# First-layer attention scores of four heads at once, one in each 32-row quarter of the array

## The chip, the cores and the metric

The kernel runs on one core of one Trainium2 chip. Its time is the device time of one execution in microseconds (us), and the smaller is the better. The engines are TensorE (PE in the profile, PEld for its weight loads), VectorE (DVE), ScalarE (ACT), GpSimd (POOL) and SyncE (SP), which issues transfers here.

## What is computed

The reference is a stack of two layers on x of 8 x 256 x 256 (batch, sequence, features). Each layer is a gated cross attention followed by a gated feed-forward part:

```python
x = x + tanh(g_xattn[0]) * xattn0(layernorm(x), ctx)     # 16 heads of 16, block mask
x = x + tanh(g_ffn[0])   * moe(layernorm(x))             # 8 experts, top 2
x = x + tanh(g_xattn[1]) * xattn1(layernorm(x), ctx)     # 16 heads of 64, no mask
x = x + tanh(g_ffn[1])   * lora_ffn(layernorm(x))
```

The first attention is where the change lies:

```python
q = (query @ Wq + bq).reshape(b, s, 16, 16)       # k and v alike
scores = einsum('bqhd,bkhd->bhqk', q, k) / sqrt(16)
mask = pos[None, :] < (pos // 64 + 1)[:, None] * 64
attn = softmax(where(mask, scores, -1e9))
out = einsum('bhqk,bkhd->bqhd', attn, v).reshape(b, s, d) @ Wo + bo
```

A query sees the keys up to the end of its own chunk of 64. So queries 0 to 127 need at most 128 keys, and queries 128 to 255 all 256.

## The kernel before

`build` runs three phases one after another: `phase_a` (first attention and routing), `phase_b` (experts) and `phase_c` (second layer). Only the first is touched. Each engine has its own program, all of them loop over the 8 batches, and in a batch over 16 slots, one for each head. What doesn't belong to a head is a job that is bound to a slot by a table written by hand, `SCHED_A`: the projections "qk0", "qk1", "v0", "v1" and the transposed input "xT" go through PSUM bank 6 (family "proj"). The work on the batch before ("rT", "bc0", "bc1", "wo0", "wo1", "x2T", "rt", "rank") goes through bank 7 (family "post"). `fill` is TensorE's side of a job and `consume` that of ScalarE or VectorE. The tables `DVE_A` and the slot numbers in GpSimd's `batch` place the other small steps: "stats" and "normalise" for the next batch, "expert_rows" and "second_choice" for the one before. Each engine works off its instructions in order, and semaphores tie the engines together.

One slot s of a batch is, engine by engine:

- TensorE: `scores` of head s into one of four score banks (`S_BANK[s % 4]`), `turn` (three 128 x 128 transposes of the probabilities of head s - 3 into the one bank `T_BANK`), the jobs of the slot, and in each fourth slot `values` of four heads, into `O_BANK`.
- VectorE: two maxima of head s, the copy of the transposed head s - 3 out of `T_BANK` into `pT`, then the slot's jobs.
- ScalarE: the exponentials of head s with their sums (L508, two of them), the masked copy of q for head s + 4, then the slot's jobs and, in each fourth slot, the copy of the output to `oT`.

A head has 16 features, and heads lie at 16 h of the 128 partitions of their half. As matmuls use all 128 rows, `masked_q` (L488) makes for each head a copy of q in which the other seven heads' rows are zero. `scores` (L873, L874) then multiplies this copy by all of k, in four products for a head: 128 queries by 64 keys, 64 by 64, 128 by 192 and 64 by 64. The 64 x 64 corners that the mask hides are set to -1e9 once, at the start. `turn` needs `pT_taken` of the head before it, since `T_BANK` is a single bank. In the second layer the maxima are taken at L1621.

The transfer of the next batch's context into `cT` is issued on SyncE's queue, behind the expert weights (L312, L313) in batch 0, once "v1" is done.

Of the kernel before, what the change touches and what calls it, by code (L numbers as in the profile page):

```python
# [85 lines left out]
DVE_A = {"stats": 2, "normalise": 4, "expert_rows": 9, "second_choice": 12}  # L86
# [75 lines left out]
def build(nc, x, ctxT, g_x, g_f, Wq0, bq0, Wk0, bk0, Wv0, bv0, Wo0, bo0, nscale, w_routerT, w_upT, w_downT,  # L162
          Wq1, Wkv1, Wo1, bo1, wiT, bi, woT, bo3, loraAT, loraB, gate_wT, gate_b, out):
    with ExitStack() as whole:
        whole.enter_context(nc.allow_non_contiguous_dma(reason="small vectors onto partitions"))
        sem = lambda name: whole.enter_context(nc.semaphore(name))
        keep = lambda name, shape, dt=F32: whole.enter_context(nc.sbuf_tensor(name, shape, dt))
        bank = [whole.enter_context(nc.psum_tensor(f"bank{i}", [P, 512], F32)) for i in range(8)]
        rows_in = nc.dram_tensor("rows_in", [ROWS_IN, D], F32, kind="Internal").ap()
        rows_out = nc.dram_tensor("rows_out", [ROWS_OUT, D], F32, kind="Internal").ap()  # L170

        x_all = keep("x_all", [P, NT, D])
        ident = keep("ident", [P, P])
# [13 lines left out]

        moe_loaded = sem("moe_loaded")
        pads_done = sem("pads_done")
        scattered = sem("scattered")  # L190
        tables_done = sem("tables_done")
        mixes_done = sem("mixes_done")

        w1_loaded = sem("w1_loaded")
        with ExitStack() as experts:
            w_up = experts.enter_context(nc.sbuf_tensor("w_up", [P, E * DC * 2 * HID], F32))
            w_dn = experts.enter_context(nc.sbuf_tensor("w_dn", [P, E * HC * D], F32))
            tab, tab2 = (experts.enter_context(nc.sbuf_tensor(n, [P, 40 * E], F32)) for n in ("tab", "tab2"))
            small = experts.enter_context(nc.sbuf_tensor("small", [P, 160], F32))
            w_up_v = w_up[:].rearrange("p (e c h) -> p e c h", e=E, c=DC)  # L200
            w_dn_v = w_dn[:].rearrange("p (e c h) -> p e c h", e=E, c=HC)
            phase_a(nc, locals())
            phase_b(nc, locals())
        phase_c(nc, locals())


def phase_a(nc, v):
# [4 lines left out]
    rows_in = v["rows_in"]  # L212
    moe_loaded, pads_done, scattered, tables_done, mixes_done = (v[k] for k in (
        "moe_loaded", "pads_done", "scattered", "tables_done", "mixes_done"))
    with ExitStack() as ctx:
# [6 lines left out]
        bqk = sb("bqk0", [P, 2, DC])  # L222
        wr = sb("wr", [P, DC, E])
        crow = sb("crow0", [P, D])
        head_mask = sb("head_mask", [P, E])
        sel = sb("sel0", [3 * NH, G0, P], F32R)
# [6 lines left out]
        qT = sb("qT0", [P, DC, S])  # L233
        kT = sb("kT0", [P, DC, S])
        qz = sb("qz", [P, 8, S])
        V = sb("V0", [P, TT, NH, SLOT0])
        prob = sb("prob0", [P, 4, 384])
        pT = sb("pT0", [P, NPT, 384])
        nmax = sb("nmax0", [P, 4, TT])
# [41 lines left out]
        qz_ready, rinv_ready = sem("qz_ready"), sem("rinv_ready")  # L281
# [50 lines left out]
        def _(pool):  # L332
# [76 lines left out]
            def batch(b, post, front):  # L409
                for s in range(NH):  # L410
# [4 lines left out]
                    if s == 6 and post:  # L415
                        post_root(b - 1)
                    if s == 9 and post:
# [21 lines left out]
        def _(act):  # L439
# [14 lines left out]
            def consume(f, job, bt):  # L454
# [28 lines left out]
            def masked_q(h, b):  # L483


                if h % 8 == 0:
                    fam["proj"].wait_taken(act, f"qk{h // 8}", b)
                act.mul(qz[:, h % 8, :], qT[:, h // 8, :], head_mask[:, h % 8:h % 8 + 1]).then_inc(qz_ready, 1)  # L488

            act.wait_ge(w_loaded, 96)  # L490
            for job in ("xT", "qk0"):
                consume(fam["proj"], job, 0)
            act.wait_ge(consts_done, CONSTS)
            for h in range(4):
                masked_q(h, 0)
            consume(fam["proj"], "v0", 0)

            def batch(b, post, front, heads=True):
                for s in range(NH):
                    H = b * NH + s  # L500
                    if heads:
# [4 lines left out]
                        act.wait_ge(nmax_ready, H + 1)  # L506
                        for t, (c0, c1) in enumerate(((0, P), (P, 3 * P))):
                            ins = act.activation(prob[:, s % 4, c0:c1], S_BANK[s % 4][:, c0:c1], ACT.Exp,  # L508
                                                 bias=nmax[:, s % 4, t:t + 1], accum_out=den[:, t, s:s + 1])
                        ins.then_inc(probs_ready, 1)  # L510
                    if heads and s < NH - 4:
                        masked_q(s + 4, b)
                    if front and s >= NH - 4:
                        masked_q(s + 4 - NH, b + 1)
                    for f, job, bt in due(SCHED_A, s, b, post, heads, front):
                        consume(fam[f], job, bt)
                    if s % G0 == G0 - 1 and (s >= 4 and heads or s < 4 and later(b)):
                        g = (s - 4) % NH // G0
                        act.wait_ge(out_ready, b * G0 + (s - 4) // G0 + 1)
                        if later(b) and s >= 4:  # L520
# [13 lines left out]
        def _(dve):  # L534
# [134 lines left out]
            dve.wait_ge(consts_done, CONSTS)  # L669
            dve.wait_ge(tables_done, 1)  # L670
# [7 lines left out]
            def batch(b, post, front, heads=True):  # L678
                for s in range(NH):
                    H = b * NH + s  # L680
                    if heads:
                        dve.wait_ge(scores_ready, H + 1)
                        sc = S_BANK[s % 4]
                        dve.tensor_reduce(nmax[:, s % 4, 0:1], sc[:, 0:P], AX.X, ALU.max, negate=True)  # L684
                        dve.tensor_reduce(nmax[:, s % 4, 1:2], sc[:, P:3 * P], AX.X, ALU.max,  # L685
                                          negate=True).then_inc(nmax_ready, 1)
                    if s >= 3 and heads or s < 3 and later(b):
                        dve.wait_ge(pT_ready, H - 2)
                        hb = (s - 3) % NPT
                        if later(b) or s - 3 >= NPT:  # L690

                            dve.wait_ge(out_ready, b * G0 + (s - 3) // G0 - 1)
# [85 lines left out]
        def _(pe):  # L778
# [71 lines left out]
            def turn(b, s):  # L850

                pe.wait_ge(probs_ready, b * NH + s - 2)
                if later(b) or s >= 4:
                    pe.wait_ge(pT_taken, b * NH + s - 3)
                o, p = T_BANK, prob[:, (s - 3) % 4, :]
# [4 lines left out]
            def scores(b, s):  # L860
                H = b * NH + s
                c = s // 8
                if s % 8 == 0:
                    fam["proj"].wait_taken(pe, f"qk{c}", b)
                pe.wait_ge(qz_ready, H + 1)
                if later(b) or s >= 4:
                    pe.wait_ge(probs_ready, H - 3)
                q, k, o = qz[:, s % 8, :], kT[:, c, :], S_BANK[s % 4]


                for t, (o0, o1) in enumerate(((0, P), (P, 3 * P))):
                    keys, q0 = o1 - o0, t * P
                    mm(o[:, o0:o1 - CHUNK], q[:, q0:q0 + P], k[:, 0:keys - CHUNK], start=True, stop=True)  # L873
                    ins = mm(o[CHUNK:P, o1 - CHUNK:o1], q[:, q0 + CHUNK:q0 + P], k[:, keys - CHUNK:keys], start=True, stop=True)  # L874
                ins.then_inc(scores_ready, 1)

            def values(b, s):
                g = (s - 4) % NH // G0
                G = b * G0 + (s - 4) // G0
                pe.wait_ge(pT_taken, b * NH + s - 3)  # L880
                if later(b) or g >= 1:
                    pe.wait_ge(out_taken, G)
                if g % 2 == 0:
                    fam["proj"].wait_taken(pe, f"v{g // 2}", b)
# [9 lines left out]
            def batch(b, post, front, heads=True):  # L894
                for s in range(NH):
                    if heads:
                        scores(b, s)
                    if s >= 3 and heads or s < 3 and later(b):
# [3 lines left out]
                    if s % G0 == G0 - 1 and (s >= 4 and heads or s < 4 and later(b)):  # L902
                        values(b, s)
# [920 lines left out]
def laid_out(i):  # L1824

    t = lambda a, *axes: np.ascontiguousarray(np.transpose(np.asarray(a), axes or None))
    n = lambda a: np.ascontiguousarray(np.asarray(a))
    return dict(
        x=n(i["x"]), ctxT=t(i["ctx_1024"], 0, 2, 1), g_x=n(i["g_xattn"]), g_f=n(i["g_ffn"]),
        Wq0=n(i["L0_xattn_Wq"]), bq0=n(i["L0_xattn_bq"]), Wk0=n(i["L0_xattn_Wk"]), bk0=n(i["L0_xattn_bk"]),  # L1830
        Wv0=n(i["L0_xattn_Wv"]), bv0=n(i["L0_xattn_bv"]), Wo0=n(i["L0_xattn_Wo"]), bo0=n(i["L0_xattn_bo"]),
# [20 lines left out]
```

## Time and profile before

| | us |
|---|---|
| median of 3 runs (lowest, highest) | 1350.17 (1349.87, 1353.01) |
| span of the profiled execution | 1351.6 |
| TensorE busy | 1245.9 |
| VectorE busy | 741.2 |
| ScalarE busy | 530.9 |
| GpSimd busy | 164.4 |

The profile is of one execution. For the profiled execution the span from the first to the last instruction is what is given, and it lies 1.4 us above the median of the runs. Matmuls are pipelined: in a timeline the time from one row's start to the next row's start is what a step takes, and a row's own length contains the tail that lies under the next. An "x" is a count of instructions. In brackets stands how long the engine was idle before a row, and what released it. The granted clock is the share of 2.4 GHz that TensorE was given.

### The profile page before, as it was taken

What the parts mean: (1) busy time and instruction counts of PE and PEld (TensorE: products, weight loads), DVE (VectorE), ACT (ScalarE), POOL (GpSimd) and SP (SyncE); (2) the same over time, 40 slices, a digit from 0 to 9 for tenths busy, and PEclk for the clock granted to TensorE, in tenths of its full rate; (3) what the DMA queues carried; (4) which work ended last, traced back from release to release, by engine and by line L of the source; (5) the groups of instructions that cost most, each with busy time, mean ns of one, the idle gap of its engine ahead of it and who ended that gap; (6) DMA issues with size and microseconds to landing.
All of it is one profiled execution on the core that took longest, in us unless ns stands there. A gap on an engine that the chain in (4) does not pass through costs nothing. (4 is left out here: it accounts for less than half of the span.)

```text
span 1351.6 us, 24512 instructions
## 1 busy us (share of the span) xinstructions
PE 1245.9 (92%) x7722; PEld 946.9 (70%) x7723; DVE 741.2 (55%) x1817; ACT 530.9 (39%) x1721; POOL 164.4 (12%) x244
## 2 busy tenths in 40 slices
PE   3899999999955999999399999999999999999996
PEld 3677777777732666666277878888788887888775
DVE  2466666666633222222466676675666757666654
ACT  2555655565501222222254343343434434343322
POOL 2011222222120000000431200100101000000000
PEclk9899999999967999999789999999999999999998
DMA  8600000000004111111410000100000000000000
GB/s 268 223 9 24 16 12 19 23 18 21 1 16 141 47 43 46 43 47 43 163 40 24 9 16 1 32 0 0 31 0 31 0 8 23 0 8 1 9 1 16
DMA packets 38863, 49.80 MB, mean 37 GB/s; under 512 B 6528, under 2 KB 33536, under 8 KB 38816
## 3 DMA queue, kind: packets, MB, share of 16 engines
q1 hardware_dynamic: 34352, 40.28, 9.1%
q0 software_dynamic: 3120, 8.52, 1.9%
q10 hardware_dynamic: 1344, 0.40, 0.1%
q8 instruction: 27, 0.44, 0.1%
q14 instruction: 20, 0.16, 0.0%
HBM read 36.60 MB, written 12.58 MB: 36 GB/s over the span
## 5 line engine op out<-in xcount | busy, mean ns | idle before, releaser
L1378 ACT ACTIVATE prob<-bank,nmax 128x256 f32<-128x256 f32 x256 | 119.2, 471 | 205.6 <-DVE nmax L1621 205.6
L508 ACT ACTIVATE prob<-bank,nmax 128x128 f32<-128x128 f32 (+1 forms) x256 | 105.6, 418 | 129.4 <-DVE nmax L685 129.3
L1058 PE MATMUL bank<-w_up,xgT 128*128 x312 | 142.6, 600 | 0.8 <-ACT xgT L1004 0.8
L873 PE MATMUL bank<-kT,qz 128*128 128x64 f32 (+1 forms) x512 | 124.9, 326 | 0.0
L1621 DVE TENSOR_REDUCE nmax<-bank 128x2 f32<-128x512 f32 x128 | 88.0, 687 | 40.4 <-PE bank L1681 37.6
L1031 DVE TENSOR_TENSOR hh<-bank,sg 128x512 f32<-128x512 f32 x39 | 27.0, 692 | 140.3 <-ACT sg L1010 140.3
L1058 PEld LDWEIGHTS bank<-w_up,xgT 128*128 128x128 f32 x312 | 57.0, 193 | 58.6 <-issue 58.6
L684 DVE TENSOR_REDUCE nmax<-bank 128x1 f32<-128x128 f32 x128 | 37.0, 289 | 102.1 <-PE bank L874 101.7
L873 PEld LDWEIGHTS bank<-kT,qz 128*128 128x128 f32 x512 | 78.2, 190 | 17.5 <-issue 6.0
L1627 DVE COPY wv<-bank 128x512 f32<-128x512 f32 x128 | 87.1, 680 | 1.1 <-PE bank L1766 1.1
L1681 PE MATMUL bank<-qk_hi 64*128 64x256 f32 x256 | 84.5, 330 | 1.0 <-DVE qk_lo L1533 1.0
L1766 PE MATMUL bank<-ident,prob 128*128 128x128 f32 x512 | 84.2, 287 | 0.4 <-DVE wv L1627 0.4
L874 PE MATMUL bank<-kT,qz 128*64 128x64 f32 x512 | 84.4, 247 | 0.0
L1010 ACT ACTIVATE sg<-bank 128x512 f32<-128x512 f32 x39 | 23.3, 598 | 137.0 <-PE bank L1058 137.0
L1533 DVE TENSOR_TENSOR qk_lo<-bank,qk_hi 128x512 fp32r<-128x512 f32 x64 | 44.3, 692 | 58.7 <-ACT qk_hi L1336 57.6
L874 PEld LDWEIGHTS bank<-kT,qz 128*64 128x64 f32 x512 | 49.1, 135 | 37.7 <-issue 29.0
L1070 PE MATMUL bank<-w_dn,hT 128*128 x312 | 73.9, 380 | 0.9 <-DVE hT L1038 0.9
L1681 PEld LDWEIGHTS bank<-qk_hi 64*128 64x128 f32 x256 | 47.2, 184 | 37.4 <-issue 32.3
L693 DVE COPY pT<-bank 128x384 f32<-128x384 f32 x128 | 70.3, 549 | 3.0 <-PE bank L858 3.0
L1681 PE MATMUL bank<-qk_hi,qk_lo 64*128 64x256 f32 x256 | 71.2, 278 | 0.0
L1681 PE MATMUL bank<-qk_lo,qk_hi 64*128 64x256 f32 x256 | 70.8, 276 | 0.0
L1789 PE MATMUL bank<-wv,V 128*64 128x256 f32 x512 | 69.5, 392 | 0.0
(296 smaller groups left out, 2926.6 us busy)
## 6 DMA issues: line engine op xcount, KB each, us to landing
w_up<-w_upT SPq DMA_DIRECT2D x8, 1024.0 KB, 14.2
xg<-rows_in SPq DMA_DIRECT2D x39, 128.0 KB, 2.0
rows_out<-yy SPq DMA_DIRECT2D x39, 128.0 KB, 1.7
w_dn<-w_downT SPq DMA_DIRECT2D x8, 512.0 KB, 12.2
cT<-ctxT SPq DMA_DIRECT2D x8, 256.0 KB, 2.7
cT_raw<-ctxT SPq DMA_DIRECT2D x8, 256.0 KB, 2.8
out<-ob SPq DMA_DIRECT2D x8, 256.0 KB, 2.2
x_all<-x SPq DMA_DIRECT2D x1, 1792.0 KB, 12.2
```

The costliest lines, as they stand in the source:

```text
L508: ins = act.activation(prob[:, s % 4, c0:c1], S_BANK[s % 4][:, c0:c1], ACT.Exp, bias=nmax[:, s % 4, t:t + 1], accum_out=den[:, t, s:s + 1])
L693: dve.tensor_copy(pT[:, hb, :], T_BANK[:, 0:384]).then_inc(pT_taken, 1)
L873: mm(o[:, o0:o1 - CHUNK], q[:, q0:q0 + P], k[:, 0:keys - CHUNK], start=True, stop=True)
L874: ins = mm(o[CHUNK:P, o1 - CHUNK:o1], q[:, q0 + CHUNK:q0 + P], k[:, keys - CHUNK:keys], start=True, stop=True)
L1058: ins = pe.matmul(o[:], xgT[:, u, c * P:c * P + P], w_up[:, bass.ds(e * (DC * 2 * HID) + (c * 2 * HID + half * HID), HID)], start=c == 0, ...
L1070: ins = pe.matmul(Y_BANK[:, 0:D], hT[:, u, c * P:c * P + P], w_dn[:, bass.ds(e * (HC * D) + c * D, D)], start=c == 0, stop=c == HC - 1)
L1378: ins = act.activation(prob[:, s % 4, t * S:t * S + S], S_BANK[s % 2][:, t * S:t * S + S], ACT.Exp, bias=nmax[:, s % 4, t:t + 1], accum_ou ...
L1621: dve.tensor_reduce(nmax[:, s % 4, :], S_BANK[s % 2][:].rearrange("p (t k) -> p t k", t=TT), AX.X, ALU.max, negate=True).then_inc(nmax_rea ...
L1627: dve.tensor_copy(pT[:, (s - 2) % NPT1, :], T_BANK[:]).then_inc(pT_taken, 1)
L1681: ins = mm(o, lhs, rhs, start=n == 0, stop=n == len(passes) - 1)
L1766: ins = pe.transpose(o[:, kt * S + t * P:kt * S + t * P + P], p[:, t * S + kt * P:t * S + kt * P + P], ident[:])
L1789: ins = mm(O_BANK[HD1 * j:HD1 * j + HD1, 0:S], V[:, g // 2 % 2, kt, g % 2 * P + HD1 * j:g % 2 * P + HD1 * j + HD1], pT[:, (2 * g + j) % NP ...
```

## The change

- k stays as it is. Of q two copies are made for each half of 8 heads, straight from PSUM on ScalarE: in copy a the rows of the heads with h % 2 = a are kept and scaled, and all others are zero. Each 32-row quarter of a half then holds one head of copy a. The masks come from two small VectorE operations at the start, and `masked_q` goes.
- Heads go in groups of four: group g takes the heads of one copy, one in each quarter. `scores(b, g)` makes 16 products of 32 rows by 64 queries: for each of two query tiles and each half of it, four products, one per head, each into the head's own bank. The weights Wv, bv and Wo are put into the heads' new order ahead of the launch.
- The next group's scores wait for the probabilities of all four heads (`probs_ready`).
- VectorE makes four maxima for a group, each over two banks at once, in the first slot of the group. `scores_ready` counts groups and `nmax_ready` pairs of heads.
- ScalarE makes the exponentials of two heads in each of the first two slots of a group, and none in the other two.
- `turn` of a slot is that of head s - 4 in place of s - 3, and `values` comes a slot later, in slots 0, 4, 8 and 12, ahead of `turn`. `prob` has 8 buffers in place of 4.
- Slots of jobs move: "bc0" 4 to 5, "x2T" 10 to 11, "rt" 12 to 13, "rank" 14 to 15, "expert_rows" 9 to 10, "second_choice" 12 to 14, and on GpSimd `post_root` 6 to 8 and `post_skip` 9 to 11.

```diff
-SCHED_A = [(1, "proj", "qk1", 0), (5, "proj", "v1", 0), (7, "proj", "xT", 1), (10, "proj", "qk0", 1),
-           (13, "proj", "v0", 1), (3, "post", "rT", -1), (4, "post", "bc0", -1), (5, "post", "bc1", -1),
-           (6, "post", "wo0", -1), (7, "post", "wo1", -1), (10, "post", "x2T", -1), (12, "post", "rt", -1),
-           (14, "post", "rank", -1)]
+           (13, "proj", "v0", 1), (3, "post", "rT", -1), (5, "post", "bc0", -1), (5, "post", "bc1", -1),
+           (6, "post", "wo0", -1), (7, "post", "wo1", -1), (11, "post", "x2T", -1), (13, "post", "rt", -1),
+           (15, "post", "rank", -1)]
...
-DVE_A = {"stats": 2, "normalise": 4, "expert_rows": 9, "second_choice": 12}
+DVE_A = {"stats": 2, "normalise": 4, "expert_rows": 10, "second_choice": 14}
...
-        bank = [whole.enter_context(nc.psum_tensor(f"bank{i}", [P, 512], F32)) for i in range(8)]
+        heads_bank = whole.enter_context(nc.psum_tensor("heads_bank", [P, 4, 512], F32))
+        bank = [heads_bank[:, i, :] for i in range(4)]
+        bank += [whole.enter_context(nc.psum_tensor(f"bank{i}", [P, 512], F32)) for i in range(4, 8)]
...
-                        act.wait_ge(qz_ready, bt * NH - 8 + 8 * c)
-                        act.wait_ge(scores_ready, bt * NH - 8 + 8 * c)
-                    act.activation(qT[:, c, :], r[:, 0:S], ACT.Identity, bias=bqk[:, 0, c:c + 1])
+                        act.wait_ge(scores_ready, bt * G0 - 2 + 2 * c)
+                    for a in range(2):
+                        act.activation(qz[:, c, a, :], r[:, 0:S], ACT.Identity, bias=bqm[:, c, a:a + 1],
+                                       scale=turn_mask[:, a:a + 1])
...
-                    if heads and s < NH - 4:
-                        masked_q(s + 4, b)
+                        if s % G0 < 2:
+                            act.wait_ge(nmax_ready, M + 1 + s % G0)
+                            for h in (s + s % G0, s + s % G0 + 1):
+                                weigh(h, 0)
+                                weigh(h, 1).then_inc(probs_ready, 1)
...
+                    if heads and s % G0 == 0:
+                        nm = nmax[:, s // G0 % 2]
+                        dve.wait_ge(scores_ready, b * G0 + s // G0 + 1)
+                        for j in (0, 2):
+                            dve.tensor_reduce(nm[:, 0, j:j + 2], heads_bank[:, j:j + 2, 0:P], AX.X, ALU.max, negate=True)
+                            dve.tensor_reduce(nm[:, 1, j:j + 2], heads_bank[:, j:j + 2, P:3 * P], AX.X, ALU.max,
+                                              negate=True).then_inc(nmax_ready, 1)
...
+            def scores(b, g):
+
+                c, a = g // 2, g % 2
+                if a == 0:
                     fam["proj"].wait_taken(pe, f"qk{c}", b)
+                if later(b) or g >= 1:
+                    pe.wait_ge(probs_ready, b * NH + g * G0)
                 for t, (o0, o1) in enumerate(((0, P), (P, 3 * P))):
+                    for n in range(2):
+                        seen, q0 = o1 - o0 - CHUNK + n * CHUNK, t * P + n * CHUNK
+                        for j in range(G0):
+                            rows = slice(SLOT0 * j, SLOT0 * j + SLOT0)
+                            ins = mm(S_BANK[j][CHUNK * n:CHUNK * n + CHUNK, o0:o0 + seen], qz[rows, c, a, q0:q0 + CHUNK],
+                                     kT[rows, c, 0:seen], start=True, stop=True)
                 ins.then_inc(scores_ready, 1)
...
                 for s in range(NH):
-                    if heads:
-                        scores(b, s)
-                    if s >= 3 and heads or s < 3 and later(b):
+                    if heads and s % G0 == 0:
+                        scores(b, s // G0)
+                    if s % G0 == 0 and (s >= 8 and heads or s < 8 and later(b)):
+                        values(b, s)
+                    if s >= 4 and heads or s < 4 and later(b):
                         turn(b, s)
                     for f, job, bt in due(SCHED_A, s, b, post, heads, front):
                         fill(fam[f], job, bt)
-                    if s % G0 == G0 - 1 and (s >= 4 and heads or s < 4 and later(b)):
-                        values(b, s)
```

## Rows read from the trace of the kernel before

**Rows 1.** The page, part 1: busy us, share, instructions of each engine.

```profile
...
PE 1245.9 (92%) x7722; PEld 946.9 (70%) x7723; DVE 741.2 (55%) x1817; ACT 530.9 (39%) x1721; POOL 164.4 (12%) x244
...
```

**Rows 2.** Windows, one batch: us, engines' busy time, clock, DMA.

```profile
...
187.70:231.08 43.38, 43.28 (x318) 32.72 (x317) 27.77 (x92) 25.33 (x94) 10.20 (x17) 1.00 0.05 18
...
```

**Rows 3.** Timeline of TensorE, 199 to 206 us: start, us, instruction.

```profile
...
199.79 0.86 PE L890 MATMUL bank<-pT,V 128*32 128x256 f32 x16
200.57 0.43 PE L873 MATMUL bank<-kT,qz 128*128 128x64 f32 x2
...
201.98 0.33 PE L856 MATMUL bank<-ident,prob 128*128 128x128 f32 x1
...
202.36 0.33 PE L873 MATMUL bank<-kT,qz 128*128 128x64 f32 x2
...
204.05 1.03 PE L797 MATMUL bank<-xnT,wq 128*128 128x256 f32 x4
...
205.78 0.33 PE L873 MATMUL bank<-kT,qz 128*128 128x64 f32 x2
...
```

**Rows 4.** Timeline of TensorE, 214 to 220 us.

```profile
...
214.53 1.06 PE L804 MATMUL bank<-wv,cT 128*128 128x128 f32 x8
215.52 0.50 PE L814 MATMUL bank<-rT,sel 48*128 48x256 f32 x2
215.94 0.43 PE L873 MATMUL bank<-kT,qz 128*128 128x64 f32 x2
...
217.73 1.89 PE L818 MATMUL bank<-wo,oTn 128*128 128x256 f32 x8
219.46 0.33 PE L873 MATMUL bank<-kT,qz 128*128 128x64 f32 x2
...
```

**Rows 5.** Window of 1 ns inside one values step, L890: matmuls, loads in flight (x).

```profile
...
199.83:199.83 0.00, 0.00 (x4) 0.00 (x7) 1.00 0.00 0
...
```

**Rows 6.** Groups by line, whole run: busy us, mean ns, idle before.

```profile
...
L508 ACT ACTIVATE prob<-bank,nmax 128x128 f32<-128x128 f32 (+1 forms) x256 | 105.6, 418 | 129.4 <-DVE nmax L685 129.3
L1621 DVE TENSOR_REDUCE nmax<-bank 128x2 f32<-128x512 f32 x128 | 88.0, 687 | 40.4 <-PE bank L1681 37.6 <-DVE am L1497 1.5
...
L488 ACT ACTIVATE qz<-qT,head_mask 128x256 f32<-128x256 f32 x128 | 64.2, 504 | 0.1
...
L685 DVE TENSOR_REDUCE nmax<-bank 128x1 f32<-128x256 f32 x128 | 53.0, 414 | 0.0
...
L609 DVE TENSOR_TENSOR oTn<-oT,bank 128x512 f32<-128x512 f32 x16 | 10.9, 684 | 7.2 <-PE bank L814 7.2
...
L616 DVE SCALAR_TENSOR_TENSOR xp<-bank,gates,x_all 128x256 f32<-128x256 f32 x16 | 7.7, 484 | 26.0 <-PE bank L818 26.0
...
```

**Rows 7.** Timeline of the phase's end, 366 to 376 us.

```profile
...
369.04 0.30 PE L856 MATMUL bank<-ident,prob 128*128 128x128 f32 x1 [0.91 <-DVE pT L693]
...
374.27 0.56 DVE L693 COPY pT<-bank 128x384 f32<-128x384 f32 x1 [1.35 <-PE bank L858]
...
374.98 0.30 PE L856 MATMUL bank<-ident,prob 128*128 128x128 f32 x1 [0.74 <-DVE pT L693]
...
375.54 0.56 DVE L693 COPY pT<-bank 128x384 f32<-128x384 f32 x1 [0.70 <-PE bank L858]
...
```

**Rows 8.** Timeline of VectorE, 236 to 240 us.

```profile
...
236.87 0.17 DVE L625 COPY lg<-bank 128x16 f32<-128x16 f32 x1 [0.18 <-PE bank L829]
...
239.47 0.16 DVE L636 TENSOR_TENSOR gap<-r 128x2 f32 x1
...
```

**Rows 9.** Windows of TensorE: stretch, us, busy (instructions), granted clock.

```profile
...
370.40:373.70 3.30, 3.30 (x24) 0.51 0.03 11
377.50:390.50 13.00, 10.50 (x36) 0.50 0.02 8
724.00:732.00 8.00, 6.27 (x48) 1.00 0.11 33
...
```

**Rows 10.** Timeline of TensorE, first instruction after 50 us.

```profile
...
55.39 1.19 PE L797 MATMUL bank<-xnT,wq 128*128 128x256 f32 x2 [6.11 <-DMA cT<-ctxT]
...
```

More of the change, by code:

```diff
@@ L414, in batch @@
                         front_shift(b + 1)
-                    if s == 6 and post:
+                    if s == 8 and post:
                         post_root(b - 1)
-                    if s == 9 and post:
+                    if s == 11 and post:
                         post_skip(b - 1)
@@ L481, in consume, with weigh @@
                              r[:, 0:TT * P].rearrange("p (t h d) -> p t h d", t=TT, h=8)).then_inc(f.taken_of(job), 1)
[L483 to L488, printed above, removed]
             act.wait_ge(w_loaded, 96)
-            for job in ("xT", "qk0"):
+            act.wait_ge(masks_done, 2)
+            for job in ("xT", "qk0", "v0"):
                 consume(fam["proj"], job, 0)
[L493 to L496, printed above, removed]
+            def weigh(s, t):
+                c0, c1 = ((0, P), (P, 3 * P))[t]
+                return act.activation(prob[:, s % NPT, c0:c1], S_BANK[s % G0][:, c0:c1], ACT.Exp,
+                                      bias=nmax[:, s // G0 % 2, t, s % G0:s % G0 + 1], accum_out=den[:, t, s:s + 1])
             def batch(b, post, front, heads=True):
                 for s in range(NH):
-                    H = b * NH + s
+                    M = (b * G0 + s // G0) * 2
                     if heads:
@@ L505, in batch @@
                             act.wait_ge(rinv_ready, b * 2)
[L506 to L510, printed above, removed]
-                    if heads and s < NH - 4:
-                        masked_q(s + 4, b)
-                    if front and s >= NH - 4:
-                        masked_q(s + 4 - NH, b + 1)
+                        if s % G0 < 2:
[3 more added lines that the diff above has]
+                                weigh(h, 1).then_inc(probs_ready, 1)
                     for f, job, bt in due(SCHED_A, s, b, post, heads, front):
                         consume(fam[f], job, bt)
-                    if s % G0 == G0 - 1 and (s >= 4 and heads or s < 4 and later(b)):
-                        g = (s - 4) % NH // G0
-                        act.wait_ge(out_ready, b * G0 + (s - 4) // G0 + 1)
-                        if later(b) and s >= 4:
+                    if s % G0 == 0 and (s >= 8 and heads or s < 8 and later(b)):
+                        g = (s - 8) % NH // G0
+                        act.wait_ge(out_ready, b * G0 + s // G0 - 1)
+                        if later(b) and s >= 8:
                             fam["post"].wait_taken(act, "bc1", b - 1)
@@ L850, in turn @@
             def turn(b, s):
[L852 to L855, printed above, removed]
+                pe.wait_ge(probs_ready, b * NH + s - 3)
+                if later(b) or s >= 5:
+                    pe.wait_ge(pT_taken, b * NH + s - 4)
+                o, p = T_BANK, prob[:, (s - 4) % NPT, :]
                 pe.transpose(o[:, 0:P], p[:, 0:P], ident[:])
@@ L895, in batch @@
                 for s in range(NH):
-                    if heads:
-                        scores(b, s)
-                    if s >= 3 and heads or s < 3 and later(b):
+                    if heads and s % G0 == 0:
+                        scores(b, s // G0)
+                    if s % G0 == 0 and (s >= 8 and heads or s < 8 and later(b)):
+                        values(b, s)
+                    if s >= 4 and heads or s < 4 and later(b):
                         turn(b, s)
@@ L901, in batch @@
                         fill(fam[f], job, bt)
-                    if s % G0 == G0 - 1 and (s >= 4 and heads or s < 4 and later(b)):
-                        values(b, s)
             batch(0, False, True)
@@ L1827, in laid_out @@
     n = lambda a: np.ascontiguousarray(np.asarray(a))
+    order = np.arange(NH * HD0).reshape(DC, G0, 2, HD0).transpose(0, 2, 1, 3).reshape(-1)
     return dict(
```

54 lines of the change are left out of this document (23 added, 31 removed).

## The prediction, made before the changed kernel ran

> **What bounds the kernel now.** I read the page's busy times first. TensorE is busy for 92% of the span, VectorE for 55% and ScalarE for 39% [rows 1]. The first-layer attention is only the first 400 us or so, so I then asked for the engines over one batch of it. Batches repeat every 43.38 us. In one of them TensorE is busy for 43.28 us, VectorE for 27.8 and ScalarE for 25.3, and the granted clock is 1.00, which is 2.4 GHz [rows 2]. The reader is to see that TensorE sets this period alone, since the other two could run it in under 28 us.
>
> The timeline of TensorE tells what fills it. From one row's start to the next, the scores of one head take 1.41 us behind a step of another tile shape. A scores step and its three transposes take 1.69 us together, of which the transposes are 0.38, so scores are 1.31 us behind transposes. The values of four heads take 0.78, a "qk" job 1.73, a "v" job 0.99, a "bc" job 0.42, and a "wo" job 1.73 [rows 3, 4]. Scores are then 1.41 + 3 x 1.31 = 5.34 us for a group of four heads, and 21.4 of the 43.4 us of a batch.
>
> **What the change does to the scores.** A group of four heads becomes 16 products (32 instructions, as each fp32 product is two passes). A pass of 256 columns costs 1.73/8 = 0.216 us [rows 3]. One quarter streams 64 + 128 + 192 + 256 = 640 columns twice, which is 5 such passes, 1.08 us. If the four quarters run one after another, the group costs 4.33 us. If they run together it is 1.08, and if the two column halves also run together it is the longest of the eight tiles, 128 + 256 = 384 columns twice, 0.65 us.
>
> The trace has no 32-row tiles, but it has 32-column ones. In the values step four matmuls are in flight at one instant [rows 5], and its 16 passes take 0.78 us, though they would be 4 x 0.65 = 2.6 in a row. It too has 384 columns twice in each tile, so 0.13 us is its price for filling and for the change of shape. I take 1.08 + 0.13 = 1.2 us for a group, with 0.78 and 4.4 as the ends. TensorE then has 43.3 - 21.4 + 4 x 1.2 = 26.7 us of work in a batch, VectorE has about 25.8 (four times 1.9, worked out below, in place of sixteen times some 0.6), and ScalarE loses sixteen copies of 0.50 [rows 6] and gains two, so 18.3. Were this a matter of busy time, the period would be about 27 us.
>
> The Trainium skill ("TensorE: Matmul & The Clock Gate", Part 3) measured 3.07x for four row tiles. By that a group would be 4.33/3.07 = 1.4 us, and a batch 0.8 us more than by my 1.2.
>
> **What it does to the order.** All four score banks now belong to one group, so the next scores wait for the last probabilities. All other work on VectorE stands behind the maxima of a whole group. I walk the four groups of a batch, each from the start of its scores.
>
> Up to the second transposes all are alike. Scores take 1.2 us and 0.1 passes until VectorE starts. It makes four maxima, two of 256 elements and two of 512 (0.41 and 0.69 us long [rows 6]; back to back about 0.33 and 0.61, since they overlap), 1.9 in all. Only then comes the copy of the transposed head. In the last batch, where nothing lies between, the next transposes start 0.71 us after the start of that copy, and the next copy 0.56 after them [rows 7]. The loop from copy to copy is 1.27; counted from the transposes' weight load, 0.03 earlier, it is 0.68 and 0.59. So the second transposes start at 1.2 + 0.1 + 1.88 + 0.68 = 3.86. TensorE, which did values and one transpose by 2.5, stands for 1.3 us. ScalarE starts at 2.4 and needs 4 x 0.8 for four heads (two exponentials of 0.42 each [rows 6]) and 0.4 for the output copy, so the probabilities are there at about 6.1, earlier than the next scores in every group below. They are hidden, with at least 2 us to spare.
>
> Group 0: transposes 0.38, qk1 1.73, transposes 0.38 and the loop of 1.27 bring the fourth transposes to 7.24; with them (0.38) and rT (four passes, 0.4, and a change of shape, 0.2) the group ends at 8.3, and at 8.45 with VectorE late from the group before.
> Group 1: 3.86 + 0.38 + v1 0.99 + bc0 0.42 = 5.65. bc0 and bc1 now share one slot and one bank, so each waits for VectorE's product of 0.68 [rows 6]: bc1 ends at 6.94 and its bank is free at 7.82. Then wo0 1.73, the 0.48 sum on VectorE with 0.37 around it, and wo1 1.73: 12.13.
> Group 2: one more loop, qk0 1.73, transposes 0.38, x2T, four transposes, 0.43: 8.2. The expert rows on VectorE (four operations of 256 elements, 1.3 us) lie beside qk0.
> Group 3: 3.86 + 0.38 + 0.99 + rt 0.9 (eight short passes, a little less than the eight of v) = 6.13. From the router's logits to the second choice VectorE needs 2.7 us [rows 8], now with a copy of 0.48 between, so "rank" can start at about 9.45 and the group ends at 9.6.
> The sum is 38.4 us, 5.0 under 43.38. TensorE works for 26.7 of these and waits for the rest. Most of the 16.6 us taken from scores turns into waits for VectorE.
>
> A page of the Trainium skill speaks against the change ("TensorEngine Tiling (Array Packing)", Performance Considerations, PSUM Bottleneck): tiling makes TensorE faster but not the emptying of PSUM. On the score banks alone that would give four times 6.1 us, 24.4, so in this walk it is the transposes' bank that is emptied too late.
>
> **The clock.** Now TensorE always has work, and its clock is 1.00. At the end of this phase the trace shows what one wait can do: TensorE stood for 0.91 us ahead of the transposes at 369.04 [rows 7], and from 370.4 to 373.7 the clock was 0.51, in effect 1.2 GHz [rows 9]. The walk has a wait of 1.3 us in each group and some of 0.9. TensorE's own terms on the path (scores, transposes, fills) are 20 us of the 38.4, and they double at half clock, so the period would be 58.4 us. With a share x of the time at half clock the period is 1/((1-x)/38.4 + x/58.4). It equals 43.38 at x = 0.33. That stretch was dense, and full clock followed it; a later one stayed at half for 13 us, in the thin end of the phase [rows 9]. Most of the new period is denser in real columns than before, since scores no longer drain between shapes. I take x = 0.2, from two or three stretches like the first (3.3 us) in a batch: 41.2 us.
>
> **Where it counts.** In batch 0 TensorE stands for 6.11 us until the transfer of cT lands, 55.39 us into the span [rows 10], and that transfer stands behind the expert weights. All that the change gains ahead of slot 10 of batch 0 is lost there, and the two small mask operations are hidden there too. From there on seven periods count. In the tail, heads 12 to 15 gain some 2 us, and the deeper pipeline (one more loop of 1.27, one more values step) costs as much: zero. The experts and the second layer don't change. Sum: 1351.6 - 7 x (43.4 - 41.2) = 1336 us of span. The span lies 1.4 above the median of the runs, so I forecast 1335 us.
>
> **Rivals.**
> (A) The same walk with the clock at 1.00 all through: 7 x 5.0 = 35, so 1315 us. For it speaks a wait of 1.7 us in the second layer, after which the clock stayed at 1.00 [rows 9]. Chance 0.25.
> (B) Slower, by the clock: with half of the time at half clock the period is 46.3, and the time 1350 + 7 x 2.95 = 1371 us. It decides from x = 0.33. For it speaks that a wait of 0.91 was enough; against it, that a doubled TensorE leaves fewer waits, and the dense stretch at 370 ended. Chance 0.24.
> (C) The row quarters don't overlap. Four groups cost 4 x 3.2 = 12.8 us more, so 51.2 a batch and 1350 + 7 x 7.8 = 1405 us. The overlap of column tiles in the values step speaks against it. Chance 0.04.
> (D) The change does more than my walk says: scores at 0.78 take off 4 x 0.4 us, and shorter waits as much again, so 35.2 a batch and 1293 us. The bound is 27 a batch, 1236 us. Chance 0.09.
> The forecast itself (1325 to 1345) has 0.38.
>
> **Numbers.** What this kernel's measurement can tell from no change is 0.3%, 4 us. Faster by more: A, D and 0.35 of the forecast, 0.69. Within 0.3%, with x near 0.33: 0.03 of the forecast and 0.05 of B, 0.08. Slower: 0.19 of B, and C, 0.23. The range reaches from D to B with 2 us more, 1293 to 1373, and leaves out C, the far part of D and the far part of B.
>
> **What would show it.** The scores group should be 1.2 us from its first row to the values step. VectorE's copy should follow four maxima, and the second transposes should start 3.86 us behind the scores. The period should be 38.4 us where the clock is 1.00, and group 1 the longest. A period with a scores group at 4 us shows C. A mean clock under 0.83 in 60 to 350 us makes it slower. It would be wrong, too, if the probabilities come later than the last fill of a group, since then ScalarE's order, which I hold for hidden, sets the end.

## The result, and the profile after

The changed kernel takes 1355.69 us in the median (1354.0 to 1356.88, 9 runs), and the kernel before took 1350.17 in the same comparison (1347.42 to 1355.06, 9 runs). The ratio is 1.0035 with a 95% interval of 1.0018 to 1.0052: slower by a third of a per cent. The forecast was 1335 us and faster by 1%. The measured time lies inside the range of 1293 to 1373, but on the other side of no change.

The scores did become cheap, and cheaper than forecast. The page, part 1, of the changed kernel [rows 1 for before]:

```profile
...
PE 1163.1 (86%) x7722; PEld 870.9 (64%) x7723; DVE 732.7 (54%) x1691; ACT 479.6 (35%) x1609; POOL 164.2 (12%) x244
...
```

TensorE is busy for 83 us less, ScalarE for 51 and VectorE for 8.5, and the time is not shorter. The window of one batch [rows 2 for before], from the x2T transposes of one batch to those of the next:

```profile
...
185.43:229.81 44.38, 33.26 (x320) 23.58 (x319) 26.76 (x76) 19.01 (x80) 10.20 (x17) 0.81 0.05 18
...
```

The period is 44.38 us where it was 43.38. TensorE is busy for 33.3 of them, and no engine fills the period. The last three columns are the granted clock, the DMA share and GB/s: the clock is 0.81 where it was 1.00. The same batch cut at the starts of its four scores steps, groups 3, 0, 1 and 2 of the walk in this order:

```profile
...
185.96:195.76 9.80, 5.56 (x83) 4.10 (x82) 6.63 (x24) 5.41 (x22) 0.03 (x1) 0.94 0.00 0
195.76:206.95 11.19, 9.62 (x73) 6.21 (x73) 5.61 (x21) 4.98 (x20) 3.98 (x4) 0.59 0.13 47
206.95:220.77 13.82, 11.09 (x94) 8.21 (x93) 8.20 (x18) 4.45 (x19) 2.21 (x3) 0.88 0.06 19
220.77:230.34 9.57, 6.99 (x74) 5.06 (x73) 6.33 (x16) 4.17 (x19) 3.98 (x9) 0.82 0.00 0
...
```

The reader is to see that the groups differ in clock, and group 0 is the one at 0.59. How that comes about stands in the timeline of TensorE over groups 3 and 0 (start, us, instruction; from one row's start to the next is what a step takes, as in [rows 3]):

```profile
...
190.75 0.96 PE L832 MATMUL bank<-wr,x2T 128*128 128x8 f32 x8
191.56 0.31 PE L859 MATMUL bank<-ident,prob 128*128 128x128 f32 x1
...
193.84 0.30 PE L859 MATMUL bank<-ident,prob 128*128 128x128 f32 x1 [1.76 <-DVE pT L696]
...
195.16 0.17 PE L837 MATMUL bank<-hot,tri 128*128 128x8 bf16 x1 [0.80 <-DVE hot L631]
...
195.76 1.58 PE L875 MATMUL heads_bank<-kT,qz 32*64 32x64 f32 x32 [0.32 <-issue]
197.27 1.51 PE L892 MATMUL bank<-pT,V 128*32 128x256 f32 x16
198.71 0.48 PE L859 MATMUL bank<-ident,prob 128*128 128x128 f32 x1
...
200.44 0.45 PE L859 MATMUL bank<-ident,prob 128*128 128x128 f32 x1 [0.83 <-DVE pT L696]
...
201.11 1.92 PE L800 MATMUL bank<-xnT,wq 128*128 128x256 f32 x4
202.82 1.91 PE L800 MATMUL bank<-cT,wk 128*128 128x256 f32 x4
204.52 0.42 PE L859 MATMUL bank<-ident,prob 128*128 128x128 f32 x1
...
205.96 0.30 PE L859 MATMUL bank<-ident,prob 128*128 128x128 f32 x1 [0.74 <-DVE pT L696]
...
206.95 0.91 PE L875 MATMUL heads_bank<-kT,qz 32*64 32x64 f32 x32
207.78 0.86 PE L892 MATMUL bank<-pT,V 128*32 128x256 f32 x16
...
210.67 0.30 PE L859 MATMUL bank<-ident,prob 128*128 128x128 f32 x1 [1.55 <-DVE pT L696]
...
```

The transposes at 193.84 waited 1.76 us and "rank" at 195.16 another 0.80. What follows is slow: the scores step takes 1.51 us (195.76 to 197.27), against 0.83 in the next group (206.95 to 207.78). The projection qk1 takes 3.41 (201.11 to 204.52), against 1.73 in [rows 3]. Two windows over this piece, TensorE alone, tell what the clock did:

```profile
...
192.10:195.20 3.10, 0.56 (x5) 0.92 0.00 0
194.80:204.90 10.10, 8.59 (x69) 0.50 0.15 52
...
```

In the first, TensorE is busy for 0.56 of 3.1 us. In the second, which begins 0.4 us before the first ends, the clock is at 0.50 (1.2 GHz) for 10.1 us, and TensorE is busy for 8.6 of them. Here the clock falls at the end of a thin stretch, and the dense work behind it pays. This is the longest of three such stretches in the batch. All three, TensorE alone:

```profile
...
194.68:204.92 10.24, 8.61 (x69) 0.50 0.15 51
215.16:218.57 3.41, 3.41 (x11) 0.50 0.00 0
225.40:228.81 3.41, 2.77 (x8) 0.50 0.00 0
...
```

They make 17.06 of the 44.38 us, and TensorE is busy for 14.79 of them, which is 87%. In the other 27.3 us, at full clock, it is busy for 18.5, which is 68%. Not every wait has a fall right behind it: after those of 1.36 us (at 189.50) and 1.55 us (at 210.67) the clock stays at 1.00 for over 4 us more.

In the scores step many matmuls are in flight at one instant (row as in [rows 5], here for the scores at 207.20):

```profile
...
207.20:207.20 0.00, 0.00 (x20) 0.00 (x10) 1.00 0.00 0
...
```

Twenty matmuls are in flight, though the step has only eight tiles; as a row's length contains its tail, the count doesn't tell how many are at work. The time tells more. The step takes 0.83 us, less than the 1.08 us that the prediction worked out for quarters that overlap and column halves that don't. By that working, quarters and column halves run together.

VectorE's order is as forecast. Its timeline after the scores at 206.95 has four maxima, 1.87 us from the first to the copy, and the second transposes wait for that copy until 210.67 (in the fence above), 3.72 us behind the scores:

```profile
...
208.11 0.42 DVE L687 TENSOR_REDUCE nmax<-heads_bank 128x2 f32<-128x256 f32 x1
208.45 0.68 DVE L688 TENSOR_REDUCE nmax<-heads_bank 128x2 f32<-128x512 f32 x1
209.05 0.41 DVE L687 TENSOR_REDUCE nmax<-heads_bank 128x2 f32<-128x256 f32 x1
209.38 0.68 DVE L688 TENSOR_REDUCE nmax<-heads_bank 128x2 f32<-128x512 f32 x1
209.98 0.54 DVE L696 COPY pT<-bank 128x384 f32<-128x384 f32 x1
...
```

### The profile page after: what moved, and what is told of

It is laid out like the page before. It is cut to its first block and busy times, and to the rows that moved or that the text cites. A ratio compares the mean times of both kernels' runs of the same rounds, so it can differ in the third digit from the quotient of the medians.

```text
span 1353.8 us, 24078 instructions
## 1 busy us (share of the span) xinstructions
PE 1163.1 (86%) x7722; PEld 870.9 (64%) x7723; DVE 732.7 (54%) x1691; ACT 479.6 (35%) x1609; POOL 164.2 (12%) x244
## 5 line engine op out<-in xcount | busy, mean ns | idle before, releaser
L1380 ACT ACTIVATE prob<-heads_bank,nmax 128x256 f32<-128x256 f32 x256 | 119.0, 470 | 205.7 <-DVE nmax L1623 205.7
L495 ACT ACTIVATE prob<-heads_bank,nmax 128x128 f32<-128x128 f32 (+1 forms) x256 | 105.0, 436 | 104.1 <-DVE nmax L688 104.1
L1060 PE MATMUL heads_bank<-w_up,xgT 128*128 x236 | 110.2, 604 | 0.8 <-ACT xgT L1006 0.8
L1623 DVE TENSOR_REDUCE nmax<-heads_bank 128x2 f32<-128x512 f32 x128 | 87.9, 687 | 41.0 <-PE heads_bank L1683 37.7
L1629 DVE COPY wv<-heads_bank 128x512 f32<-128x512 f32 x128 | 87.0, 680 | 1.1 <-PE heads_bank L1768 1.1
L1683 PE MATMUL heads_bank<-qk_hi 64*128 64x256 f32 x256 | 84.5, 330 | 1.0 <-DVE qk_lo L1535 1.0
L1768 PE MATMUL heads_bank<-ident,prob 128*128 128x128 f32 x512 | 83.9, 286 | 0.4 <-DVE wv L1629 0.4
L1683 PE MATMUL heads_bank<-qk_hi,qk_lo 64*128 64x256 f32 x256 | 71.2, 278 | 0.0
L1683 PE MATMUL heads_bank<-qk_lo,qk_hi 64*128 64x256 f32 x256 | 70.8, 277 | 0.0
L1791 PE MATMUL heads_bank<-wv,V 128*64 128x256 f32 x512 | 69.4, 392 | 0.0
```

The costliest lines, as they stand in the source:

```text
L495: return act.activation(prob[:, s % NPT, c0:c1], S_BANK[s % G0][:, c0:c1], ACT.Exp, bias=nmax[:, s // G0 % 2, t, s % G0:s % G0 + 1], accum ...
L1060: ins = pe.matmul(o[:], xgT[:, u, c * P:c * P + P], w_up[:, bass.ds(e * (DC * 2 * HID) + (c * 2 * HID + half * HID), HID)], start=c == 0, ...
L1380: ins = act.activation(prob[:, s % 4, t * S:t * S + S], S_BANK[s % 2][:, t * S:t * S + S], ACT.Exp, bias=nmax[:, s % 4, t:t + 1], accum_ou ...
L1623: dve.tensor_reduce(nmax[:, s % 4, :], S_BANK[s % 2][:].rearrange("p (t k) -> p t k", t=TT), AX.X, ALU.max, negate=True).then_inc(nmax_rea ...
L1629: dve.tensor_copy(pT[:, (s - 2) % NPT1, :], T_BANK[:]).then_inc(pT_taken, 1)
L1683: ins = mm(o, lhs, rhs, start=n == 0, stop=n == len(passes) - 1)
```

## The experiments

Two theories were held against each other. In the clock theory the change would be worth some 5 us a batch, and TensorE's waits lower its clock just ahead of dense work, which costs that gain. In the order theory the waits themselves, and not the clock, cost the gain. All experiments are built on the changed kernel, and the extra products and transposes in them have results that nobody reads. In the table, the clock is the mean granted clock from 60 to 340 us of the profiled run, and the period is the mean over the five batches between the x2T transposes in the loops of batch 1 and of batch 6, from the same profile.

| run | median us | ratio to before, 95% | clock | period us |
|---|---|---|---|---|
| before | 1350.17 | 1 | 1.00 | 43.39 |
| the changed kernel | 1355.69 | 1.0035 (1.0018 to 1.0052) | 0.81 | 44.37 |
| e1, extra products in 4 waits | 1333.1 | 0.9856 (0.9824 to 0.9889) | 0.92 | 41.05 |
| e2, extra products in 8 waits | 1318.0 | 0.9742 (0.9709 to 0.9775) | 0.96 | 39.46 |
| e3, transposes instead | 1317.7 | 0.9751 (0.9716 to 0.9787) | 0.98 | 39.49 |
| e4, copy between the maxima | 1318.8 | 0.9753 (0.9720 to 0.9785) | 0.88 | 39.78 |
| e5, e4 and bc0 in slot 4 | 1307.5 | 0.9664 (0.9612 to 0.9716) | 0.89 | 37.84 |
| e6, e4 and extra products | 1295.0 | 0.9578 (0.9523 to 0.9633) | 0.97 | 36.16 |
| e7, e5 and extra products | 1287.2 | 0.9510 (0.9456 to 0.9564) | 0.97 | 34.90 |
| e8, e5, rt and second choice a slot earlier | 1298.1 | 0.9597 (0.9545 to 0.9649) | 0.91 | 35.96 |
| e9, e8 and extra products | 1285.4 | 0.9500 (0.9460 to 0.9540) | 0.96 | 34.56 |
| e10, scores made twice | 1351.1 | 0.9995 (0.9971 to 1.0019) | 0.87 | 44.47 |

In e7 and e9 the clock is 1.00 from 62 to 316 us. Their 0.97 and 0.96 come from the ends of the window: in the faster runs the phase is over sooner, and the window reaches into its thin end.

**e1: extra products in the four waits behind the scores.**

```diff
+            IDLE = [(0, "proj", "qk1", 0, 3), (4, "proj", "v1", 0, 3), (8, "proj", "qk0", 1, 3), (12, "proj", "v0", 1, 3)]
+
+            def idle_work(s, b, post, front, heads):
+                for slot, f, job, d, n in IDLE:
+                    if slot == s and (post, heads, front)[d + 1]:
+                        fam[f].wait_free(pe, job, b + d)
+                        r = fam[f].bank(job)
+                        for _ in range(n):
+                            mm(r[:, 0:S], wq[:, 0, 0:P], wk[:, 0, :], start=True, stop=True)
...
                         turn(b, s)
+                        idle_work(s, b, post, front, heads)
```

The products go into a job's bank while it is free, and the job later writes over them.

> The changed kernel with three extra 256-column products on TensorE (some 1.3 us at full clock, results unused) behind the transposes of slots 0, 4, 8 and 12, where it stood for 1.4 to 1.8 us. Clock theory (the loss is that TensorE's waits bring its clock down to half, just ahead of dense work): the mean granted clock in 60 to 360 us rises from 0.81 to about 0.9, the period falls from 44.4 to about 41 us, the time to about 1330 us although TensorE has 5 us more work in a batch. Order theory (the waits themselves cost the gain, the clock costs little): the period stays at 44 or grows, 1355 us or more.

Windows of TensorE from 60 to 340 us, first of the changed kernel and then of e1 (us, busy, instructions, granted clock, DMA):

```profile
...
60.00:340.00 280.00, 209.69 (x2018) 0.81 0.05 17
...
```

```profile
...
60.00:340.00 280.00, 235.80 (x2340) 0.92 0.05 17
...
```

The run has more instructions in the same 280 us and a clock of 0.92. It took 1333.1 us, against 1330 by the clock theory and 1355 or more by the order theory. TensorE got 5.2 us more work in a batch (12 products of 0.43 us), and the batch became 3.3 us shorter.

**e2: extra products in eight waits.**

```diff
-            IDLE = [(0, "proj", "qk1", 0, 3), (4, "proj", "v1", 0, 3), (8, "proj", "qk0", 1, 3), (12, "proj", "v0", 1, 3)]
+            IDLE = [(0, "proj", "qk1", 0, 3), (4, "proj", "v1", 0, 3), (8, "proj", "qk0", 1, 4), (12, "proj", "v0", 1, 3),
+                    (2, "post", "rT", -1, 1), (9, "post", "x2T", -1, 1), (14, "post", "rank", -1, 3), (15, "post", "rank", -1, 1)]
```

> As the one before, with extra products also in the waits of slots 2, 9, 14 and 15 (0.43, 0.43, 1.3 and 0.43 us), and four in slot 8. Clock theory: the clock stays at 0.95 or more, the period comes to 38 us, the time to 1310 us. Order theory: 1355 us or more, as every extra product can only push.

The windows of two neighbouring batches of e2, all engines (as in [rows 2]):

```profile
...
212.72:251.27 38.55, 34.90 (x357) 25.46 (x356) 26.69 (x76) 19.00 (x80) 10.21 (x16) 1.00 0.06 20
251.27:291.37 40.10, 36.44 (x357) 26.63 (x356) 26.70 (x76) 19.00 (x80) 10.20 (x16) 0.96 0.06 20
...
```

The first batch is at full clock all through, and it takes 38.55 us. The next has one stretch at half clock and takes 40.10. The median is 1318.0 us; the expectation of 0.95 or more for the clock held, and the time is 8 us above the expected 1310, since not all batches are like the first. That is 38 us less than the changed kernel, with more work in it.

**e3: transposes in place of the extra products.**

```diff
-                        for _ in range(n):
-                            mm(r[:, 0:S], wq[:, 0, 0:P], wk[:, 0, :], start=True, stop=True)
+                        for _ in range(4 * n):
+                            pe.transpose(r[:, 0:P], wq[:, 0, 0:P], ident[:])
```

> As the one before, with four 128-column transposes in place of each extra product, so TensorE is as busy by the profile. If being busy is what keeps the clock, this gives the same, 1310 us and a clock of 0.95. If only products count and transposes don't, the clock stays at 0.8 or below and the time at 1355 us or more.

```profile
...
60.00:340.00 280.00, 250.26 (x2798) 0.98 0.05 17
...
```

The clock in that window is 0.98 and the time 1317.7 us. So transposes keep the clock as well as products do, and the second expectation fell.

**e4: the copy between the two pairs of maxima.**

```diff
                         dve.wait_ge(scores_ready, b * G0 + s // G0 + 1)
-                        for j in (0, 2):
-                            dve.tensor_reduce(nm[:, 0, j:j + 2], ...
-                            dve.tensor_reduce(nm[:, 1, j:j + 2], ...
+                        pair_max(nm, 0)
                     if s >= 4 and heads or s < 4 and later(b):
...
                         dve.tensor_copy(pT[:, hb, :], T_BANK[:, 0:384]).then_inc(pT_taken, 1)
+                    if heads and s % G0 == 0:
+                        pair_max(nm, 2)
```

> The changed kernel with the copy of the first transposed head between the two pairs of maxima on VectorE, in place of behind all four. The second transposes start 0.94 us earlier in each group. Clock theory: 3.8 us less waiting in a batch and a clock a little higher, 0.85: period 40, 1325 us. If the order isn't what sets the period (the probabilities are), the second pair's later maxima cost as much again: 1355 us.

VectorE's timeline shows the copy of the first transposed head with the second pair of maxima behind it:

```profile
...
226.38 0.56 DVE L698 COPY pT<-bank 128x384 f32<-128x384 f32 x1 [1.33 <-PE bank L865]
226.85 0.41 DVE L681 TENSOR_REDUCE nmax<-heads_bank 128x2 f32<-128x256 f32 x1
227.18 0.68 DVE L682 TENSOR_REDUCE nmax<-heads_bank 128x2 f32<-128x512 f32 x1
...
```

The windows of two neighbouring batches:

```profile
...
171.86:212.97 41.11, 32.37 (x319) 22.80 (x318) 26.70 (x76) 19.15 (x80) 11.51 (x17) 0.83 0.06 19
212.97:249.89 36.92, 27.93 (x320) 19.46 (x319) 26.61 (x76) 18.91 (x80) 8.91 (x15) 0.95 0.06 21
...
```

It took 1318.8 us, 6 less than the clock theory had said, with VectorE's and TensorE's work the same as in the changed kernel. So the order matters too: the waits behind the maxima were on the path. The clock rose as well, from 0.81 to 0.88, and how the 37 us divide between the two is not shown. But the two batches price the clock by themselves. They run the same work in the same order, and the one at a clock of 0.83 takes 41.11 us, the one at 0.95 takes 36.92, 4.2 us apart. TensorE is idle for 8.7 us of the one and 9.0 of the other, so the difference is all in its busy time, 32.4 against 27.9.

**e5: bc0 back in slot 4, with e4.**

```diff
-(5, "post", "bc0", -1)
+(4, "post", "bc0", -1)
```

> The copy between the maxima, and bc0 back in slot 4, so that bc0 and bc1 no longer wait for each other in one slot. If the shared slot's wait of 0.88 us for VectorE's product is on the path, the period falls from 36.9 to 36.0 us or a little less (bc0 then lies in the wait of slot 4), and the time from 1319 to 1313 us. If it is hidden: 1319 us.

It took 1307.5 us, 11 less than e4 where 6 were expected. The shared slot of bc0 and bc1 was on the path.

**e6 and e7: extra products, with e4 and with e5.**

```diff
+            IDLE = [(0, "proj", "qk1", 0, 1), (4, "proj", "v1", 0, 1), (8, "proj", "qk0", 1, 1), (12, "proj", "v0", 1, 1),
+                    (2, "post", "rT", -1, 1), (9, "post", "x2T", -1, 1), (14, "post", "rank", -1, 3), (15, "post", "rank", -1, 1)]
```

The entry of slot 4 is left out in e7.

> The copy between the maxima, and extra products in the waits that are left (0.43 us in slots 0, 4, 8, 12, 2, 9 and 15, 1.3 in slot 14). Clock theory: with the copy between, the mean clock in 60 to 350 us was 0.88; it rises to 0.97, the period falls from 36.9 to 35 us, the time to 1306 us. Order theory: the waits alone set 36.9 us, 1319 us or more.

> All three: the copy between the maxima, bc0 in slot 4 and the extra products (none in slot 4). Clock theory: period 34 us, 1300 us. Order theory: as the first of this set, 1313 us or more.

e6 took 1295.0 us and e7 1287.2. In both the clock rose to 0.97, and both came in under what the clock theory had said by 11 and 13 us.

**e8: rt and the second choice one slot earlier, with e5.**

```diff
-(13, "post", "rt", -1)
+(12, "post", "rt", -1)
...
-"second_choice": 14
+"second_choice": 13
```

> The copy between the maxima, bc0 in slot 4, the router's job (rt) back in slot 12 and the second choice in slot 13 in place of 14, without extra products. TensorE waits 1.77 us for the last transposes and 0.81 us for rank in the run with the copy between; the move puts the 2.7 us of VectorE a slot earlier, where the third transposes then come later by about 1.1 us. Net gain 1 us in a batch: 1306 us. If the order costs as much as it gives: 1313 us, as without the move.

It took 1298.1 us, 9 less than e5 where 7 were expected. Two neighbouring batches of this run, all engines:

```profile
...
125.72:163.54 37.82, 30.27 (x320) 21.54 (x319) 26.59 (x76) 19.14 (x80) 10.23 (x16) 0.86 0.06 21
163.54:198.10 34.56, 26.51 (x320) 19.21 (x319) 26.41 (x76) 18.93 (x80) 10.23 (x16) 1.00 0.07 23
...
```

These are the same instructions of the same kernel without any extra products. At full clock the batch takes 34.56 us, and 3.3 us more at 0.86. TensorE's busy time is 3.8 us longer, and its idle time 0.5 shorter (7.6 us against 8.1). With code, order and work the same, what differs is the clock.

**e9: extra products, with e8.**

```diff
+            IDLE = [(0, "proj", "qk1", 0, 1), (8, "proj", "qk0", 1, 1), (12, "proj", "v0", 1, 1), (2, "post", "rT", -1, 1),
+                    (9, "post", "x2T", -1, 1), (13, "post", "rank", -1, 2), (14, "post", "rank", -1, 3)]
```

> The run with rt in slot 12 and the second choice in slot 13, with extra products in its waits (0.43 us in slots 0, 2, 8, 9 and 12, 0.87 in slot 13, 1.3 in slot 14). Clock theory: the mean clock rises from 0.91 to 0.97 and the time falls from 1298 to about 1282 us, the lowest of all. If the extra products only push by now: 1298 us or more.

The window of one batch:

```profile
...
195.06:229.61 34.55, 30.85 (x340) 22.43 (x338) 26.41 (x76) 19.00 (x80) 10.20 (x16) 1.00 0.07 23
...
```

At a clock of 1.00 a batch takes 34.55 us, and a batch of e8 at that clock takes 34.56. So the extra products of e9 don't lengthen a batch at full clock, and what e9 gains on e8 is that all batches from 62 to 316 us have that clock. The median is 1285.4 us, 5.0% under the kernel before. e7 with 1287.2 can't be told from it: the intervals of the two ratios overlap. These two are the fastest versions of the study, and both carry extra products.

**e10: the scores made twice, on the changed kernel.**

```diff
-                for t, (o0, o1) in enumerate(((0, P), (P, 3 * P))):
+                for t, (o0, o1) in [*enumerate(((0, P), (P, 3 * P)))] * 2:
```

> The changed kernel with each group's 16 score products made twice, the second time over the first with the same result. This prices the scores step where it stands, on the path in each group: 4 x 0.83 us a batch at full clock, 23 us in all, so 1379 us if the clock stays as it is. Clock theory: TensorE is then busier, the mean clock rises from 0.81 to about 0.86, and that gives back some 10 us: 1368 us.

Window of TensorE from 60 to 340 us, and one doubled scores step at full clock:

```profile
...
60.00:340.00 280.00, 213.99 (x2855) 0.87 0.05 17
...
187.46 1.59 PE L875 MATMUL heads_bank<-kT,qz 32*64 32x64 f32 x64
188.99 0.86 PE L892 MATMUL bank<-pT,V 128*32 128x256 f32 x16
...
```

The median is 1351.1 us (10 runs, 1348.15 to 1357.21; the profiled run is at the upper end). Twice the scores are no slower than once: the medians are 4.6 us apart the other way, and the intervals of the two ratios, 0.9971 to 1.0019 and 1.0018 to 1.0052, just touch. The order theory had 1379 us. The clock theory had 1368, with a clock of 0.86; the clock came to 0.87. The doubled step takes 1.53 us from its first row to the values, 0.7 more than the single one and not 0.83, so 2.8 us of work were added to a batch at full clock and not 3.3. That makes about 4 of the 17 us by which the expectation was too high; for the rest the clock gave back more than expected. On balance, the added 2.8 us a batch cost nothing.

## Why the prediction was wrong, step by step

- **TensorE sets the period before, and scores are 21.4 of its 43.4 us**: held. Nothing in the trace after speaks against it.
- **The scores group, 1.2 us with 0.78 and 4.4 as the ends**: 0.83 at full clock. The quarters overlap, so rival (C) is out, and by the working above so do the column halves. Mis-sized by 0.37 us a group, 1.5 a batch, in the change's favour. The values step had the right number in it, since it too has 384 columns twice in its longest tile and takes 0.78.
- **The order, with the second transposes 3.86 us behind the scores**: with scores at 0.83 the walk says 3.49, and the trace has 3.54 in group 3 (185.96 to 189.50), 3.72 in group 1 and 4.00 in group 2 (220.77 to 224.77). The four maxima, the loop of 1.27, the shared slot of bc0 and bc1, and the wait ahead of "rank" came where the walk had them. Group 1 is the longest. The probabilities are hidden: in group 1 the last exponential ends 5.7 us behind the start of the scores (212.67), and the next scores come at 220.77. e4, e5 and e8 each took a wait away that the walk had on the path, and each gained.
- **The full-clock period of 38.4 us**, or 36.9 with the cheaper scores: the changed kernel has no batch at full clock. An estimate from its own rows: if the 14.79 us of busy time at half clock took half as long and the waits stayed, the batch of 44.38 would take 37.0. The batch of e2 at 1.00 takes 38.55 with extra products in the waits. So the walk was not far off.
- **The clock, x = 0.2**: this is the step that failed, in its share and in its price. The mean clock is 0.81 and not 0.9, so x is 0.38. I had two or three stretches of 3.3 us in mind. There are three, but one of them lasts 10.2 us, over the dense work of group 0; the other two last 3.4.
- **The price of half clock**: too low, and the share alone doesn't make the change slower. By the prediction's own formula, with both its periods 1.5 and 3.0 us shorter for the cheaper scores, x = 0.38 gives 1/(0.62/36.9 + 0.38/55.4) = 42.3 us, and the break-even moves from 0.33 to 0.45. Measured are 44.4. The formula spreads the half-clock time evenly over a batch, so that it costs 5.4 us here. In the trace it lies on dense work: TensorE is busy for 14.79 of the 17.06 us at half clock, and half of that, 7.4 us, is what they cost if all of it was on the path. With the walk's 36.9 that makes 44.3 us, next to the 44.4 measured. This is an estimate from the rows; that the same work in the same order takes longer by its busy time alone is what the batches of e4 and e8 show, by 4.2 and 3.3 us. With the prediction's uncorrected periods the formula gives 44.1 at x = 0.38, close to the measurement by luck: scores that were priced too high make up for a clock that was priced too low. By the same luck the sign that it named, a mean clock under 0.83, fits the 0.81 of a slower kernel.
- **Where it counts**: in batch 0 TensorE waits for cT until 55.02 us (55.39 in [rows 10]), as forecast. From there the periods are not all alike. To the first x2T transposes the changed kernel takes 41.7 us against 45.5, 3.8 less, although its clock there is 0.84 against 0.95. The next five periods are longer by 1.0 each, the one behind them by 0.3 (41.79 against 41.49), and the tail, from there to the last rank, by 0.5 (43.75 against 43.25), near the zero that was taken. So the profiled spans, 1351.6 and 1353.8, are only 2.2 us apart. The medians are 5.5 apart, as the profiled run of the kernel before (1353.01) was one of its slower ones; why those differ isn't shown.
- **Rival (B)**, slower by the clock, is what happened. Its time of 1371 us was too high: it took x = 0.5, and seven longer periods where the first came out shorter.

The sum in the terms of the prediction: 5.0 us a batch from the walk and 1.5 from the cheaper scores would have given 6.5; the clock took 7.5, where the forecast had 2.8 for it (41.2 - 38.4), and a batch came out 1.0 us longer than before.

## What to carry to other kernels

When a change takes much work from the engine that sets the period and puts waits in its place, price its clock ahead of all else. In the trace before, one wait of 0.9 us in work without any other gap was followed by half clock, and that row was in the prediction, with a weight that was too low; one of 1.7 us in the second layer was not, so the length of a wait alone doesn't tell. Look where the thin stretches lie and what comes behind them, since it is that work which runs at half clock. The order of the other engines' queues is part of such a change: with the copy moved between two pairs of maxima and three jobs moved by a slot, the same scores made the kernel 4% faster than before (e8), and with the waits filled 5% (e9).

## What the runs showed of the hardware

Work without a use can shorten a kernel: extra products or transposes in TensorE's waits raised the clock from 0.81 to between 0.92 and 0.98 and took 23 to 38 us off (e1 to e3), and scores made twice cost nothing on balance (e10). In e9 what they bring is the clock alone: at full clock a batch takes 34.55 us with them and 34.56 without them (e8). Transposes counted as much as products: 0.98 and 0.96.

Thirty-two fp32 passes of 32 rows by 64 columns took 0.83 us in eight tiles, and in a row they would be 4.33 us by [rows 3]: 5.2 times. The Trainium skill ("TensorE: Matmul & The Clock Gate", Part 3) has 3.07x for four row tiles and 10.6x for sixteen tiles of both kinds, measured at 512 columns; the eight tiles here, at 64 to 256 columns, lie between.
